# A transformer tower on one core: the end of attention and the first feed-forward batches interleaved in another order

## The chip, the cores and the metric

The kernel runs on one core of a Trainium2 chip. The metric is the device time of one launch in microseconds (us). Median before: 1196.58 us of 3 runs (1196.14 to 1199.88). Engines are called PE (TensorE, matmul), DVE (VectorE), ACT (ScalarE), POOL (GpSimd) and SP (SyncE, which here only issues DMAs). Each runs its own instructions in order and waits on semaphores.

## The reference

Sixteen sequences of 512 tokens, 192 wide, pass three layers (cut from the reference):

```python
h = tok_layer(x, wte, W_proj, ln_w, ln_b, W_val, W_out, trace0)   # 16 x 512 x 192
h = h + attention(layernorm(h), w_qkv, w_out)   # 12 heads of 16, keys are also the values
h = h + ffn(layernorm(h), w_fc, b_fc, w_proj, b_proj, alpha_e, alpha_r)

# attention
q, k, v = split(x @ w_qkv);  p = softmax(q k^T * 192**-0.5);  out = (p k) @ w_out
# ffn: the weights are first multiplied by mixing masks made of alpha_e (3) x alpha_r (3)
W0 = w_fc * C0;  b0 = b_fc * c0b;  W1 = w_proj * C1;  b1 = b_proj * c1b
out = gelu_tanh(x @ W0^T + b0) @ W1^T + b1      # 192 -> 768 -> 192
```

## The kernel before

All is written by hand: each engine has its own Python function that lists its instructions in order, and a dozen tables of step numbers (`VALUES_AT`, `OUT_AT`, `SPLIT_AT`, ...) say at which step of a batch an operation stands. Nothing is scheduled automatically. B = 16 batches (0 to 15). Most matmuls are in float32 parts: a value is split into a high part (rounded) and a low part (the difference), and products of parts are summed.

**Attention.** `sequence(b, par, ...)` exists once for each engine and handles batch b in 24 steps. At each step PE makes two score matmuls (`scores`), ACT takes their exponential (`exp`), and at the five steps of `VALUES_AT` PE multiplies four steps' exponentials with the keys (`values`, two halves of 8 matmuls, i = 0 and 1; the sixth, u = 5, stands at step 2 of the next batch). PE's score matmuls wait until the exponential two steps before has been taken; two score buffers exist. `o_copy(b, par, g)` (ACT) moves a third of the heads' result out of PSUM. The softmax sums go out to memory and back so as to be spread over partitions (`store_sums`, `load_small` on SP), are inverted on DVE (`reciprocals`), go out again (`store_recip`) and come back broadcast (`load_wide`). POOL then multiplies (`divide`), ACT rounds to the high part (`a_high`, at the two steps of `SPLIT_AT`), POOL makes the low part (`low`), PE multiplies with the output weights (`out_tiles`, at `OUT_AT`, 12 matmuls each), ACT copies to `y` (`y_copy`), SP stores it (`store_y`). All that from the sums on is done for batch b-1 while batch b runs. `move_up` moves half of the heads of batch b to other partitions by four small DMAs; `o_copy(.., 2)` of the same batch waits for them.

In the last batch (b = 15, `last=True`) there is no next batch, so DVE has no maxima to take and instead does what is left of the mixing of the feed-forward weights: `mix` (nine in all, five of them here) and `mix_end`, at steps 0 to 4 in DVE's list, ahead of `reciprocals(14)`. After that: `ffn_sums`, `ffn_statistics`, `ffn_variances`, `ffn_normalise` for feed-forward batch 0. POOL, after its part of batch 15, splits the mixed weights (`w0_hi`, `w0_lo`, `w1c`), and SP then copies them by seven DMAs into `w0c`.

**Feed-forward.** For batch n: SP loads the two summands (`load_sums`), DVE adds them and takes mean and variance, POOL the reciprocal root (`ffn_deviations`), DVE normalises, PE transposes (`ffn_transpose`), ACT and DVE split into parts (`ffn_high`, `ffn_low`), PE makes six products (`up`, 5 matmuls each), ACT two gelus each, POOL the low part (`low_act`), PE 4 x 12 matmuls (`down`), DVE adds (`result`), SP stores. `up` of batch n is interleaved with the transposes of n+1 and followed by `down` of n-1. Batches 0 and 1 stand ahead of a loop over the rest.

What is left of attention batch 15 is done inside feed-forward batch 0: `attention_gpsimd_end` (POOL, ahead of its first `low_act`), `attention_scalar_end` and `attention_scalar_last` (ACT, after its second and fourth pair of gelus), `attention_tensor_end` (PE, 24 matmuls, after its fourth `up`), `attention_sync_end` (SP).

## Time and profile before

| | |
|---|---|
| median of 3 runs | 1196.58 us |
| the profiled execution's own time | 1195.85 us |
| its span, first to last instruction | 1194.1 us |
| PE busy | 1077.3 us (90%) |
| DVE busy | 833.8 us (70%) |
| ACT busy | 705.4 us (59%) |
| POOL busy | 536.4 us (45%) |
| mean granted TensorE clock | 0.960 |

Read it by time: the token layer takes the first part, attention runs to about 923 us, the feed-forward part from there to the end. The granted clock is given as a share of 2.4 GHz: 1.00 is 2.4 GHz, 0.50 is 1.2 GHz, and a value between is a stretch that holds both.

### The profile page before, as it was taken

What the parts mean: (1) busy time and instruction counts of PE and PEld (TensorE: products, weight loads), DVE (VectorE), ACT (ScalarE), POOL (GpSimd) and SP (SyncE); (2) the same over time, 40 slices, a digit from 0 to 9 for tenths busy, and PEclk for the clock granted to TensorE, in tenths of its full rate; (3) what the DMA queues carried; (4) which work ended last, traced back from release to release, by engine and by line L of the source; (5) the groups of instructions that cost most, each with busy time, mean ns of one, the idle gap of its engine ahead of it and who ended that gap; (6) DMA issues with size and microseconds to landing.
All of it is one profiled execution on the core that took longest, in us unless ns stands there. A gap on an engine that the chain in (4) does not pass through costs nothing.

```text
span 1194.1 us, 21589 instructions
## 1 busy us (share of the span) xinstructions
PE 1077.3 (90%) x6156; PEld 614.8 (51%) x6156; DVE 833.8 (70%) x1869; ACT 705.4 (59%) x961; POOL 536.4 (45%) x539
## 2 busy tenths in 40 slices
PE   2788678999999999999999999999887399999998
PEld 0787423334344344344344344343232289999998
DVE  3894586787877877877877877878781356666662
ACT  0564214776767667677767767666576265555552
POOL 7760551332514514424424325224005287777773
PEclk9899867999999999999999999999998699999999
DMA  8325563335444444444444444433311422222211
GB/s 191 84 66 163 136 199 111 97 112 139 121 123 139 124 122 129 124 126 132 117 136 133 115 134 121 114 109 113 91 47 38 119 80 80 79 79 79 79 53 41
DMA packets 111522, 131.21 MB, mean 110 GB/s; under 512 B 21217, under 2 KB 90592, under 8 KB 111472
## 3 DMA queue, kind: packets, MB, share of 16 engines
q1 hardware_dynamic: 107920, 123.92, 35.8%
q0 software_dynamic: 3072, 6.30, 2.0%
q10 hardware_dynamic: 480, 0.39, 0.2%
q8 instruction: 24, 0.39, 0.1%
q14 instruction: 26, 0.21, 0.1%
HBM read 80.57 MB, written 44.86 MB: 105 GB/s over the span
## 4 chain that ended last, share of the span: by engine, by line
PE 65%; DVE 15%; DMA 6%; issue 6%; SPq 4%; POOL 2%; ACT 2%; DVEq 0%; POOLq 0%; ACTq 0%
PE ps L1388 12%; PE ps L1346 11%; PE ps L1375 9%; PE ps L1694 8%; DVE mx L1219 8%; PE ps L1704 6%; PE ps L1330 4%; DMA recip_one<-recip_d 3%; PE ps L1706 3%; PE ps L1322 3%; SPq L698 3%; PE ps L1397 2%; DMA wout_s<-wout 1%; PE ps L676 1%; PE ps L1338 1%
## 5 line engine op out<-in xcount | busy, mean ns | idle before, releaser
L1219 DVE TENSOR_REDUCE mx<-ps 128x1 f32<-128x512 f32 x768 | 494.0, 684 | 139.7 <-PE ps L1346 136.9
L1082 ACT ACTIVATE wide<-ps 128x1024 f32<-128x1024 f32 x384 | 379.8, 1021 | 82.3 <-PE ps L1375 81.1
L1388 PE MATMUL ps<-wide,kaug 128*32 128x512 f32 x1536 | 196.8, 610 | 0.0
L1346 PE MATMUL ps<-k_even,q_even 96*128 96x512 bf16 x384 | 145.3, 403 | 15.0 <-DVE mx L1219 11.2
L1346 PE MATMUL ps<-wide 96*128 96x512 bf16 x384 | 138.4, 386 | 15.1 <-DVE mx L1219 6.7
L933 POOL TENSOR_TENSOR rest<-x,part 128x512 f32<-128x512 f32 x45 | 52.1, 1158 | 188.7 <-ACT part L1049 180.0
L1620 ACT ACTIVATE wide<-ps,b 128x512 f32<-128x512 f32 x96 | 66.7, 695 | 110.0 <-PE ps L1694 110.0
L1588 POOL TENSOR_TENSOR act_lo<-wide,act_hi 128x512 fp32r<-128x512 f32 x96 | 122.1, 1305 | 3.8 <-ACT act_hi L1623 3.7
L1375 PE MATMUL ps<-wide 98*128 98x512 bf16 x384 | 113.9, 385 | 9.5 <-ACT wide L1082 9.2
L1375 PE MATMUL ps<-q_even,k_even 98*128 98x512 bf16 x384 | 114.7, 384 | 2.6 <-ACT wide L1082 2.2
L1704 PE MATMUL ps<-w1c,act_hi 128*128 128x384 f32 x384 | 110.9, 360 | 0.0
L1346 PEld LDWEIGHTS ps<-k_even,q_even 96*128 96x128 bf16 x384 | 35.7, 97 | 122.1 <-DVE mx L1219 101.7
L1346 PEld LDWEIGHTS ps<-wide 96*128 96x128 bf16 x384 | 35.5, 97 | 120.1 <-DVE mx L1219 93.0
L1706 PE MATMUL ps<-w1c,act_lo 128*128 128x192 f32 x384 | 96.9, 252 | 0.0
L927 POOL TENSOR_TENSOR mroom<-ve,half 128x2 f32<-128x2 f32 x32 | 22.3, 697 | 155.6 <-DVE ve L1200 155.6
L1388 PEld LDWEIGHTS ps<-wide,kaug 128*32 128x32 f32 x1536 | 35.8, 109 | 87.3 <-issue 86.2
L918 POOL TENSOR_TENSOR o_pair<-o_pair,recip_pair 128x512 f32<-128x512 f32 x15 | 19.1, 1272 | 132.0 <-DMA recip_one<-recip_d 132.0
L1706 PEld LDWEIGHTS ps<-w1c,act_lo 128*128 128x128 f32 x384 | 73.3, 191 | 0.7
L1694 PE MATMUL ps<-lx_or_zc,w0c 128*128 128x512 f32 x240 | 61.9, 410 | 11.7 <-DMA w0c<-w_lo 11.7
L1704 PEld LDWEIGHTS ps<-w1c,act_hi 128*128 128x128 f32 x384 | 72.0, 188 | 0.7
L320 POOL DMA_INDIRECT tok<-wte,idx x64 | 60.9, 952 | 20.3 <-issue 19.2
L1623 ACT ACTIVATE act_hi<-ps,b 128x512 fp32r<-128x512 f32 x96 | 66.3, 690 | 0.0
(196 smaller groups left out, 1700.2 us busy)
## 6 DMA issues: line engine op xcount, KB each, us to landing
wide<-parts_d SPq DMA_DIRECT2D x288, 64.0 KB, 2.8
parts_d<-part SPq DMA_DIRECT2D x45, 384.0 KB, 2.7
q_even<-parts_d SPq DMA_DIRECT2D x144, 64.0 KB, 2.7
k_even<-parts_d SPq DMA_DIRECT2D x138, 64.0 KB, 2.6
lnx_d<-wide SPq DMA_DIRECT2D x16, 384.0 KB, 5.1
h_d<-h SPq DMA_DIRECT2D x16, 384.0 KB, 2.9
y_d<-y SPq DMA_DIRECT2D x16, 384.0 KB, 2.8
rstd_b<-rstd_d SPq DMA_DIRECT2D x16, 256.0 KB, 3.5
```

Source lines behind the costliest of these rows:

```text
L320: pool.indirect_dma_start(out=tok[:, t, :], out_offset=None, in_=wte, in_offset=bass.IndirectOffsetOnAxis(ap=idx[:, t:t + 1], axis=0)).the ...
L1082: act.activation(E[:, u % 2, s % 4, :, :], ps[:, 2 * (s % 2):2 * (s % 2) + 2, :], ACT.Exp, scale=SCALE).then_inc(a_exp, 1)
L1219: dve.tensor_reduce(mx[:, k % NT, k // NT:k // NT + 1], ps[:, 4 + k % 2, :], AX_X, ALU.max, negate=True).then_inc(v_mx, 1)
L1346: pe.matmul(ps[:, 4 + k % 2, :], qs[par][0:ST, h, t * P:(t + 1) * P], ks[par][0:ST, h, :], start=True, stop=True).then_inc(t_mx, 1)
L1375: last = pe.matmul(ps[:, 2 * (s % 2) + i, :], ks[par][0:ROWS, h, t * P:(t + 1) * P], qs[par][0:ROWS, h, :], start=True, stop=True)
L1388: last = pe.matmul(ps[32 * j:32 * j + 32, 6, :], kaug[par][:, t, 4 * (u // 2) + j, :], E[:, u % 2, j, i, :], start=(t == 0), stop=(t == NT ...
L1588: pool.tensor_tensor(act_lo[k][:, m, :], act_s[k][:, m, :], act_hi[k][:, m, :].bitcast(F32), ALU.subtract).then_inc(f_lo, 1)
L1620: act.activation(act_s[k][:, m, :], bank, ACT.Gelu_apprx_tanh, bias=b0[:, m:m + 1]).then_inc(f_act, 1)
L1623: act.activation(act_hi[k][:, m, :], bank, ACT.Gelu_apprx_tanh, bias=b0[:, m:m + 1]).then_inc(f_act, 1)
L1694: last = pe.matmul(ps[:, (2 * k + m) % 4, :], w0c[:, w, m * P:(m + 1) * P], zc[k][:, z_part, :], start=(j == 0), stop=(j == len(USES) - 1))
L1704: pe.matmul(bank, act_hi[k][:, m, t * P:(t + 1) * P], w1c[:, m, :, :].rearrange("p a e -> p (a e)"), start=(m == 0), stop=False)
L1706: last = pe.matmul(bank[:, 0:D], act_lo[k][:, m, t * P:(t + 1) * P], w1c[:, m, 0, :], start=False, stop=(m == HC - 1))
```

## The change

No arithmetic is added or left out. The order is changed on all five engines, and one buffer (`act_lo0`) moves.

- Last attention batch, PE: the two halves of `values` stand at successive steps instead of in one; `out_tiles` of batch 14 at steps 21 and 23 instead of 18 and 21; the transposes of feed-forward batch 0 at steps 13 and 14 instead of after the batch.
- ACT: the steps of `o_copy`, `a_high` (17, 18 instead of 13, 16) and `y_copy` follow; `ffn_high` of batch 0 comes after the exponentials of steps 15 and 16.
- DVE: `mix` 4, 5, 6, then sums, statistics and variance of feed-forward batch 0, then `reciprocals(14)`, normalise, then `mix` 7, 8 and `mix_end`. `reciprocals(15)` stands between the variance and the normalise of feed-forward batch 1.
- POOL: the reciprocal root of feed-forward batch 0 ahead of its part of batch 15; `attention_gpsimd_end` after `low_act` of batch 0.
- SP: the seven `w0c` DMAs ahead of `move_up(15)`; the loads of feed-forward batches 1 and 2 ahead of the last sums.
- `attention_tensor_end`, `attention_scalar_end` and `attention_scalar_last` stand after feed-forward batch 1, ahead of the loop. `act_lo0` lies over `part2` and what follows it, and no longer over buffers that the end of attention still reads.

```diff
-MIX_AT = (0, 1, 2, 3, 4)
+VALUES_LAST = (5, 9, 13, 18, 21)
+TRANSPOSE_AT = (13, 14)
+SPLIT_LAST = (17, 18)
+OUT_LAST = (21, 23)
...
-        act_lo = [over("act_lo0", [P, HC, S], F32R, places["kaug0"] + HC * S * 4),
+        act_lo = [over("act_lo0", [P, HC, S], F32R, places["part2"]),
...
+        def load_w0(sp):
+            sp.wait_ge(p_w0, 2)
+            sp.wait_ge(p_w0c, 1)
+            for to, at, r, of, frm, n in W0_PIECES:
+                part_w = (w0_hi, w0_lo)[r]
+                sp.dma_start(w0c[at:at + n, to, :].bitcast(F32), part_w[frm:frm + n, of, :].bitcast(F32)).then_inc(d_w0c, 16)
...
                 store_sums(b, par, 1)
+                if last:
+                    load_w0(sp)
                 move_up(b, par)
...
             sequence(B - 1, 1, far=False, ahead=False, front=False, last=True)
+            sp.wait_ge(t_pv, 6 * B - 1)
+            sp.wait_ge(d_h0, 16 * B)
+            load_sums(sp, 1, 1)
+            load_sums(sp, 2, 0)
             store_sums(B - 1, 1, 2)
             load_small(B - 1)
             store_recip(B - 1)
-            sp.wait_ge(p_w0, 2)
-            sp.wait_ge(p_w0c, 1)
-            for to, at, r, of, frm, n in W0_PIECES:
...
             sequence(B - 2, 0, far=False, ahead=False, front=False)
+            ffn_deviations(pool, 0)
             sequence(B - 1, 1, far=False, ahead=False, front=False)
...
-            sequence(B - 1, 1, ahead=False, front=False, last=True)
+            for ij in (4, 5, 6):
+                mix(dve, ij)
             dve.wait_ge(t_kt, 2 * B)
             ffn_sums(dve, 0, 0)
             ffn_statistics(dve, 0, 0)
             ffn_variances(dve, 0)
+            reciprocals(B - 2)
             ffn_normalise(dve, 0, 0)
-            reciprocals(B - 1)
+            for ij in (7, 8):
+                mix(dve, ij)
+            mix_end(dve)
             ffn_low(dve, 0, 0)
...
+                        if last:
+                            if s - i in VALUES_LAST:
+                                values(b, par, VALUES_LAST.index(s - i), i)
+                            if s - i == LAST_VALUES_AT:
+                                values(b - 1, 1 - par, 5, i)
+                            continue
...
+                    if last and s in TRANSPOSE_AT:
+                        ffn_transpose(pe, 0, TRANSPOSE_AT.index(s))
...
             for i in range(2):
+                pe.wait_ge(f_res, 3 + i)
                 for t in range(2):
...
             residual(0, 0)
             ffn_deviations(pool, 1)
+            sequence(0, 0)
             attention_gpsimd_end(pool)
-            sequence(0, 0)
             sequence(1, 1)
...
+            sums_reciprocals(dve, B - 1)
             ffn_normalise(dve, 1, 1)
             sequence(0, 0, first=True)
             sequence(1, 1)
+            dve.wait_ge(d_y, 16 * B)
...
             sequence(0, 0, first=True)
+            sequence(1, 1)
+            attention_tensor_end(pe)
             pe.wait_ge(a_y, 2 * B)
-            sequence(1, 1)
```

SP's queue around the weights (`w0c`), before: the rows from `store_sums(15, .., 1)` (line 752) to the loads of feed-forward batches 1 and 2 (line 638).

```order
L752 DMA sums_d<-o_one 4x512 [waits a_o]
L757 DMA o_pair<-o_one 16x512 [waits d_sums0]
L757 DMA o_pair<-o_one 16x512 x3
L781 DMA y_d<-y 128x768 [waits a_y]
L752 DMA sums_d<-o_one 4x512 [waits a_o]
L763 DMA sums<-sums_d 128x48 [waits d_sums1,d_sums2,d_sums0,d_rc]
L769 DMA recip_d<-sums 128x48 [waits v_rc,d_wide]
L888 DMA w0c<-w_hi 96x768 [waits p_w0c,p_w0]
L888 DMA w0c<-w_hi 32x768
L888 DMA w0c<-w_lo 96x768
```

The same place of the changed kernel, whose line numbers are its own (701 to 786 for 698 to 776):

```order
L762 DMA sums_d<-o_one 4x512 [waits a_o]
L709 DMA w0c<-w_hi 96x768 [waits p_w0c,p_w0]
L709 DMA w0c<-w_hi 32x768
L709 DMA w0c<-w_lo 96x768
L709 DMA w0c<-w_lo 32x768
L709 DMA w0c<-w_hi 64x768 x2
L709 DMA w0c<-w_lo 64x768
L767 DMA o_pair<-o_one 16x512 [waits d_sums0]
L767 DMA o_pair<-o_one 16x512 x3
L791 DMA y_d<-y 128x768 [waits a_y]
L641 DMA wide<-h_d 128x768 [waits d_h0,t_pv]
L641 DMA wide<-y_d 128x768
```

The weights' DMAs stand ahead of the four of `move_up(15)` and of the store of `y`; the last sums of batch 15 no longer stand between.

PE's order from the end of attention into feed-forward batch 0, before (line 1388 is `values`, 676 the transposes, 1694 `up`, 1545 the output products of batch 15):

```order
L1388 MATMUL ps<-wide,kaug 32x512 [waits a_exp]
L1388 MATMUL ps<-wide,kaug 32x512 x7
L676 MATMUL ps<-ident,x 128x128 [waits f_z]
L676 MATMUL ps<-ident,x 128x128 x3
L676 MATMUL ps<-ident,x 64x128 x4
L1694 MATMUL ps<-lx_or_zc,w0c 128x512 [waits f_zl,p_w1c,d_w0c]
L1694 MATMUL ps<-lx_or_zc,w0c 128x512 x19
L1545 MATMUL ps<-wout_c,atc 128x192 [waits p_al,a_y,a_o]
L1545 MATMUL ps<-wout_c,atc 128x192 x23
L1694 MATMUL ps<-lx_or_zc,w0c 128x512 [waits f_act]
```

Now (1399 is `values`, 1710 `up`, 679 the transposes; the output products are line 1563):

```order
L1399 MATMUL ps<-wide,kaug 32x512 [waits a_exp]
L1399 MATMUL ps<-wide,kaug 32x512 x7
L1710 MATMUL ps<-lx_or_zc,w0c 128x512 [waits f_zl,p_w1c,d_w0c]
L1710 MATMUL ps<-lx_or_zc,w0c 128x512 x19
L1710 MATMUL ps<-lx_or_zc,w0c 128x512 [waits f_act]
L1710 MATMUL ps<-lx_or_zc,w0c 128x512 x4
L679 MATMUL ps<-ident,x 128x128 [waits f_zl,f_z]
```

and, at the end of `down` of batch 0, just ahead of the loop:

```order
L1722 MATMUL ps<-w1c,act_lo_54 128x192
L1563 MATMUL ps<-wout_c,atc 128x192 [waits p_al,f_res,a_y,a_o]
L1563 MATMUL ps<-wout_c,atc 128x192 x11
L1563 MATMUL ps<-wout_c,atc 128x192 [waits f_res]
L1563 MATMUL ps<-wout_c,atc 128x192 x11
L1742 UNCONDITIONAL_BRANCH [waits a_y]
```

The transposes have left the end of attention, and the 24 output products have gone from between the fourth and the fifth `up` to behind both first batches.

## Rows read from the trace of the kernel before

**Rows 1.** Windows: us; each engine's busy us (instructions); PE clock; DMA share; GB/s
```profile
890.00:900.00 10.00, 8.07 (x40) 1.77 (x44) 7.54 (x21) 7.70 (x9) 0.00 (x0) 0.83 0.10 32
...
930.00:940.00 10.00, 4.56 (x11) 3.59 (x12) 0.00 (x0) 1.27 (x2) 0.00 (x0) 0.50 0.90 234
...
1000.00:1040.00 40.00, 40.00 (x237) 36.49 (x236) 26.91 (x72) 19.67 (x36) 28.30 (x31) 1.00 0.21 69
```

**Rows 2.** Timeline of PE: start us, us, engine, line, form, [idle before <- releaser]
```profile
887.05 1.92 PE L1388 MATMUL ps<-wide,kaug 128*32 128x512 f32 x16
...
893.27 3.28 PE L1388 MATMUL ps<-wide,kaug 128*32 128x512 f32 x16
...
913.23 1.58 PE L1397 MATMUL ps<-wout_c,atc 128*128 128x192 f32 x12
...
935.44 7.19 PE L1694 MATMUL ps<-lx_or_zc,w0c 128*128 128x512 f32 x20 [11.66 <-DMA w0c<-w_lo]
952.57 5.24 PE L1545 MATMUL ps<-wout_c,atc 128*128 128x192 f32 x24 [9.94 <-POOL atc L1026]
...
958.85 1.03 PE L676 MATMUL ps<-ident,x 128*128 128x128 f32 x8
...
962.33 6.07 PE L1694 MATMUL ps<-zc,w0c 128*128 128x512 f32 x25 [1.28 <-issue]
```

**Rows 3.** Chain that ended last: start us, us, what
```profile
897.43 6.05 DMA recip_one<-recip_d
...
977.67 5.86 PE ps L1694 x25
```

**Rows 4.** Timeline of ACT
```profile
881.32 2.85 ACT L1082 ACTIVATE wide<-ps 128x1024 f32<-128x1024 f32 x3 [1.32 <-PE ps L1375]
...
889.55 4.85 ACT L1082 ACTIVATE wide<-ps 128x1024 f32<-128x1024 f32 x5 [0.82 <-PE ps L1375]
...
904.91 0.62 ACT L1100 CAST atc<-o_pair 128x512 fp32r<-128x512 f32 x1 [4.92 <-POOL o_pair L918]
```

**Rows 5.** Timeline of DVE
```profile
885.96 0.52 DVE L196 TENSOR_SCALAR c<-c,a 96x576 f32<-96x576 f32 x1
...
891.25 1.75 DVE L208 TENSOR_TENSOR w<-w,c 96x1536 f32<-96x1536 f32 x1
...
894.66 0.45 DVE L1235 RECIPROCAL sums<-sums 128x48 f32<-128x48 f32 x1
895.03 0.90 DVE L645 TENSOR_TENSOR x<-rest 128x768 f32<-128x768 f32 x1
...
921.21 1.25 DVE L667 TENSOR_SCALAR x<-x,mv,rstd 128x192 f32<-128x192 f32 x4 [23.50 <-POOL rstd L661]
...
943.53 0.96 DVE L645 TENSOR_TENSOR wide<-wide 128x768 f32<-128x768 f32 x1 [14.97 <-DMA wide<-y_d]
...
947.41 5.13 DVE L667 TENSOR_SCALAR x<-wide,mv,rstd 128x192 f32<-128x192 f32 x4 [1.13 <-POOL rstd L661]
```

**Rows 6.** Timeline of SP's DMA issues: start us, us, line, what
```profile
887.33 0.32 SPq L763 DMA_DIRECT2D sums<-sums_d  x1
...
914.56 2.48 SPq L757 DMA_DIRECT2D o_pair<-o_one  x4
...
927.80 1.18 SPq L888 DMA_DIRECT2D w0c<-w_hi  x2
```

**Rows 7.** Timeline of POOL
```profile
909.25 1.27 POOL L910 TENSOR_TENSOR atc<-o_one,atc 128x512 fp32r<-128x512 f32 x1 [1.93 <-ACT atc L1100]
...
912.00 3.46 POOL L1007 TENSOR_TENSOR w_lo<-w,w_hi 96x1536 fp32r<-96x1536 f32 x1
915.52 0.74 POOL L1011 MEMSET w0c<- 64x768 f32 x1
```

**Rows 8.** DMA issues of 918 to 945: KB each, us to landing
```profile
wide<-y_d SPq DMA_DIRECT2D x1, 384.0 KB, 9.3
```

**Rows 9.** Page, costliest groups: line, form, count | busy us, mean ns | idle before
```profile
L1588 POOL TENSOR_TENSOR act_lo<-wide,act_hi 128x512 fp32r<-128x512 f32 x96 | 122.1, 1305 | 3.8 <-ACT act_hi L1623 3.7
```

More of the change, by code:

```diff
@@ L1110, in sequence @@
                         m_copy(b, 1)
-                    if s == LAST_VALUES_AT and not first:
+                    if s == LAST_VALUES_AT + last and not first:
                         o_copy(b - 1, 1 - par, 2)
+                    if last and s - 2 in TRANSPOSE_AT:
+                        if s - 2 == TRANSPOSE_AT[0]:
+                            act.wait_ge(t_pr, 3 * B)
+                        ffn_high(act, 0, 0, TRANSPOSE_AT.index(s - 2))
                     if s in H0_AT and ahead:
@@ L1120, in sequence @@
                         lnx_high(b + 4, par, HIGH_AT.index(s))
-                    if s in SPLIT_AT and not first:
-                        a_high(b - 1, 1 - par, SPLIT_AT.index(s))
-                    if s in OUT_AT and not first:
-                        y_copy(b - 1, OUT_AT.index(s))
+                    if s in (SPLIT_LAST if last else SPLIT_AT) and not first:
+                        a_high(b - 1, 1 - par, (SPLIT_LAST if last else SPLIT_AT).index(s))
+                    if s in (OUT_LAST if last else OUT_AT) and not first:
+                        y_copy(b - 1, (OUT_LAST if last else OUT_AT).index(s))
                     if s == EARLY_MAX_AT and not last:
@@ L1172, in attention_scalar @@
             o_copy(B - 1, 1, 2)
-            act.wait_ge(t_pr, 3 * B)
-            for c in range(2):
-                ffn_high(act, 0, 0, c)
         def attention_scalar_end(act):
@@ L1231, in split_max, with sequence @@
                                   ALU.subtract).then_inc(v_mp, 1)
-            def reciprocals(n):
-                wait_apart(dve, d_small, 16 * n + 16, passed)
-                dve.reciprocal(sums[:, :], sums[:, :]).then_inc(v_rc, 1)
-            def sequence(b, par, first=False, ahead=True, front=True, last=False):
+            def sequence(b, par, first=False, ahead=True, front=True):
                 k = 0
@@ L1241, in sequence @@
                     for place in range(5):
-                        if place == 0 and s == SPLIT_MAX_AT and not last:
+                        if place == 0 and s == SPLIT_MAX_AT:
                             split_max(b + 1, 0)
@@ L1252, in sequence @@
                                 reciprocals(b - 1)
-                            if s in MIX_AT and last:
-                                mix(dve, 4 + MIX_AT.index(s))
-                                if s == MIX_AT[-1]:
-                                    mix_end(dve)
-                        if not last:
-                            for _ in range(counts[place]):
-                                maxima(b + 1, k)
-                                k += 1
-                if not last:
-                    split_max(b + 1, 1)
+                        for _ in range(counts[place]):
+                            maxima(b + 1, k)
+                            k += 1
+                split_max(b + 1, 1)
             dve.wait_ge(c_m, 7)
@@ L1457, in sequence @@
                         project(b + 2, par, c, 1)
-                    if s in OUT_AT and not first:
-                        i = OUT_AT.index(s)
+                    if s in (OUT_LAST if last else OUT_AT) and not first:
+                        i = (OUT_LAST if last else OUT_AT).index(s)
                         if i == 0 and front:
@@ L1534, in attention_tensor @@
                 values(B - 1, 1, 5, i)
-            for i in range(2):
-                ffn_transpose(pe, 0, i)
         def attention_tensor_end(pe):
@@ L1715, in sequence @@
                     up(n, k, m)
-                    if first and m == 3:
-                        attention_tensor_end(pe)
                 if not first:
```

35 lines of the change are left out of this document (16 added, 19 removed).

## The prediction

> **What bounds the kernel now.** I read the windows first. From 1000 us on PE is busy for 40.00 of 40 us at the full clock [rows 1]: the feed-forward loop is bound by PE, so whatever brings its start forward brings the end forward by as much. The chain that ended last has the loop's first `up` at 977.67 [rows 3]. The change touches the 96 us ahead of it, where PE is not the bound: 8.07 of 10 us in 890 to 900, and 4.56 of 10 us at half clock in 930 to 940 [rows 1].
>
> PE's timeline shows the two large holes there: 11.66 us until the weights `w0c` land, ending at 935.44, and 9.94 us until POOL's low part of batch 15's heads is there, ending at 952.57 [rows 2]. A third is seen on ACT: 4.92 us at 904.91, where `a_high(14)` waits for `divide(14)` [rows 4]. The chain passes there too, through the broadcast of the reciprocals, 6.05 us from 897.43 [rows 3]; its start is `reciprocals(14)` at 894.66, directly behind the mixing of the weights [rows 5], though the load it needs was issued at 887.33 [rows 6].
>
> **The change, part by part.** All times are of the profiled execution (own time 1195.85 us, 0.73 below the median 1196.58; the span of 1194.1 lies inside it).
>
> *Reciprocals of batch 14.* Three `mix` now end at 885.96, where the fourth began [rows 5]. Then come sum, statistics and variance of feed-forward batch 0: 2.75 us (from 943.53 to 946.28, which is 947.41 less 1.13 of idle [rows 5]), to 888.7. `reciprocals(14)` needs the load issued at 887.33, here some 0.5 later because the last `values(14)` now ends a step later: I take 889.6, 5.1 sooner than 894.66. From there to the landed broadcast it was 8.82 us (894.66 to 903.48 [rows 3, 5]): 898.4, and with a POOL operation of 1.27 [rows 7] 899.7. The stall of 4.92 goes. What is late next is not this: normalise (1.25) and then `mix` 7, 8 and `mix_end` (8.7 us, from 885.96 to 894.66 [rows 5]) end at about 900, while POOL wants the mixed weights only after `low(14)`, below.
>
> *When `a_high(14)` is done.* ACT's first exponential starts at 881.32, and five in a row take 4.85, so 0.97 each [rows 4]. To the end of step 18: 19 exponentials 18.4, and seven copies (two `ffn_high`, two `a_high`, two `o_copy`, one of the maxima) at the 0.62 of the one shown [rows 4], 4.3; together 22.7, to 904.0. To it come ACT's waits for PE. A full `values` took 1.92 us and ACT had waited 0.82 when it came through [rows 2, 4]; halves spread it, but transposes of 1.03 in all [rows 2] come in at steps 13 and 14. Between nothing and 4 us (five times 0.82) I take 2: 906.0. The cover of the transposes is ACT's own work; where they stand PE is the later of the two for two steps, which the 2 us contain.
>
> *Weights.* Before, from the start of `low(14, 1)` at 909.25 to the end of the memset at 916.26, POOL needed 7.0 [rows 7]. It starts at once behind `a_high`: 913.0. From the first of SP's seven issues to the first `up`, the copies took 935.44 - 927.80 = 7.6 us [rows 2, 6]. In the queue nothing else large is under way. So the first `up` starts at 920.6 instead of 935.44: **14.8 sooner.** PE's attention work ends before that: ahead of 918 even if clocked low.
>
> *What is queued behind the weights.* On SP, `move_up(15)` (2.48 us [rows 6]) now stands behind a wait for POOL and seven issues of about 0.6 (1.18 for two [rows 6]), so it ends at about 919.8. Behind it in turn: ACT's last `o_copy`, and behind that the gelus; they run from about 923.5, and only the fifth `up` needs the first. The first four take 7.19 at the half clock [rows 2], to 927.7, so this wait is hidden. The fifth ends at about 929.
>
> *Loads of feed-forward batch 1.* Issued by about 920.9 (a store of `y` and two issues behind `move_up`). Before, the second took 9.3 us to land [rows 8] behind the broadcasts and the weights. At the 234 GB/s of 930 to 940 [rows 1] the store and the two loads, 1.15 MB, need 4.9, and with batch 2's loads beside them 1.9 MB need 8.2. I take 6.6 out of 4.9 to 9.3: 927.5. Then 2.75 to the variance, 1.13 to the root [rows 5]: 931.4. `reciprocals(15)` stands between; its sums go out and back behind those loads, and I estimate them at 931, so they cost nothing, with up to 3 us if they lag. The normalise took 1.25 alone and 5.13 beside POOL operations [rows 5]; now POOL has six `low_act` of 1.305 [rows 9] to make at exactly that time. I take the row it is nearest to, 5.13: transposes start at 936.5 instead of 958.85. That is 15.9 us after the first `up` instead of 23.4: **7.5 more.** The Trainium skill (SBUF — State Buffer, "Who interferes with whom") says that VectorE and GpSimd share one port pair, that a two-port VectorE operation waits until the other's instruction is over, and that order of issue decides who blocks; four operations each behind one `low_act` would be 5.2, and the trace's 5.13 agrees with it. The same section speaks against one more place: `mix_end`, with two inputs in SBUF, now lies beside `divide(14)`, and could hold it by one instruction, 1.75; that is inside the 4 us that `divide` has to spare.
>
> *Clock.* PE stands idle from 929 to 936.5. After 11.66 us of idle it ran 20 matmuls in 7.19, against 25 in 6.07 at full clock [rows 2]: the transposes and the sixth `up` will be at half clock. From transposes to `up(1, 0)` it was 3.48 (958.85 to 962.33 [rows 2]); I add **1.0** (between 0 and 3.5): 941.0.
>
> *Batch 1 and the output products.* From `up(1, 0)` to the loop it was 962.33 to 977.67, 15.3 [rows 2, 3]: 956.3. The 24 output products come on top here. Twelve took 1.58 at full clock, 24 took 5.24 at half clock [rows 2]; PE has just been dense for 15 us, so 3.1. The branch to the loop then waits for `y`, 0.7 (one copy of 0.62 [rows 4] and its signals). **3.8 back:** loop at 960.1. Their inputs: `divide(15)` and `low(15)` are four POOL operations of 1.27 [rows 7] around two ACT copies after the last gelu at about 951; they end near 954, covered by `down(0)`; without that cover each us counts.
>
> *Sum.* 14.8 + 7.5 - 1.0 - 3.8 = **17.5** (977.67 to 960.1). 1195.85 - 17.5 = 1178.3; as a median 0.7 more: 1179.0.
>
> **Rivals.**
> - *It goes better.* The loads land after 4.9 (1.7 less), the normalise finds gaps between the `low_act` (3.88 less): 17.5 + 5.6 = 23, so 1173.5. For it: the queue is emptier than before. Against: POOL's six operations wait for exactly the root that also frees the normalise.
> - *Half clock or POOL order eats part.* PE fell to half clock in 890 to 900 before (0.83 over the window, a `values` 3.28 instead of 1.92 [rows 1, 2]). If it does so again ahead of step 18, `a_high(14)` is 2 to 3 later; `reciprocals(15)` may lag 3. Later, POOL makes `low_act` of batch 1 only from 954, six of 1.305 [rows 9], then the root for batch 3 at about 963 and the normalise to 965, while PE wants that batch at 966: one us to spare, and up to 3 to lose. Together some 5: 1184.
> - *Slower than before.* The wait for POOL now stands at the head of SP's queue, and `move_up(15)`, ACT's gelus and the loads of batches 1 and 2 stand behind it. Each us by which the weights are late moves all of it by one. The gain is gone when the memset ends at 913.0 + 17.5 = 930.5; slower by over 0.3% from 934 on. It would have to come from `reciprocals(14)` behind the sum for feed-forward batch 0, that is, from a late load of that batch. But before, the same sum started at once behind the reciprocals, at 895.03 [rows 5], so it lands by 895 at the latest; that makes the reciprocals 3 later than before and the end still 9 sooner. 1200 would need a delay not seen.
> - *No effect:* if the loop were not bound by PE, the gain would be waited away in it. 40.00 of 40 us says otherwise [rows 1].
>
> The Trainium skill (TensorE: Matmul & The Clock Gate, "What's actually happening") says that throttled is the default state and activity releases it. By this rule the thinner stretch of steps 15 to 20, where ACT has four extra copies and PE little, would put PE at 1.2 GHz; the second rival has that case, and no row of before has these steps in their new order.
>
> **Numbers.** The forecast, 1175.5 to 1182.5: 0.58. Better: 0.15. Part eaten, to 1191: 0.20. No effect: 0.03. Slower: 0.04. The range 1174 to 1187 leaves out about 0.1 of the better cases' low side and the late end of the second rival, with the last two: under 0.2. 0.3%, 3.6 us, is about what a measurement of this kernel tells from no change. Faster 0.93, same 0.03, slower 0.04.
>
> **What the changed profile would show.** Reciprocals of 14 near 889.6, no wait of ACT for `divide`; w0_lo ended near 912 and the first `up` at 920.6; the last transposes before `up(0, 5)` at 936.5, behind a normalise of about 5 us; 24 output products in about 3.1 ahead of a loop start near 960; from there 14 batches as before. Wrong would be: the weights later than 915 (ACT's waits mis-sized), the normalise waiting for `reciprocals(15)`, or PE with holes in the loop's first turn.

## The result and the profile after

| | before | changed |
|---|---|---|
| median of 4 runs | 1198.23 us (1196.14 to 1200.96) | 1178.27 us (1176.83 to 1179.07) |
| ratio | | 0.9832, 95% interval 0.9812 to 0.9853 |
| the profiled execution's own time | 1195.85 us | 1176.83 us |
| its span | 1194.1 us | 1175.1 us |
| mean granted TensorE clock | 0.960 | 0.968 |

The changed kernel is faster by 1.7%. In the profiled pair the difference is 19.0 us. Both traces run alike up to the fourth `mix`: DVE starts it at 879.79 now and at 879.98 before. So the stages can be laid beside each other with a shift of 0.2 us at most.

**PE.** The timeline of PE after, with the columns of [rows 2]: start us, us, engine, line, form, and idle before with its releaser. Lines are those of the changed kernel (1399 `values`, 679 transposes, 1408 output products of batch 14, 1710 `up`, 1563 output products of batch 15).

```profile
897.25 0.66 PE L679 MATMUL ps<-ident,x 128*128 128x128 f32 x4
...
912.65 1.67 PE L1408 MATMUL ps<-wout_c,atc 128*128 128x192 f32 x12
...
920.91 8.27 PE L1710 MATMUL ps<-lx_or_zc,w0c 128*128 128x512 f32 x25 [4.73 <-DMA w0c<-w_lo]
934.85 1.97 PE L679 MATMUL ps<-ident,x 128*128 128x128 f32 x8 [5.67 <-DVE x L670]
936.47 2.48 PE L1710 MATMUL ps<-lx_or_zc,w0c 128*128 128x512 f32 x5
938.75 6.29 PE L1710 MATMUL ps<-zc,w0c 128*128 128x512 f32 x25
...
954.15 1.50 PE L1563 MATMUL ps<-wout_c,atc 128*128 128x192 f32 x12
955.96 1.59 PE L1563 MATMUL ps<-wout_c,atc 128*128 128x192 f32 x12 [0.31 <-DVE h L1669]
958.42 6.09 PE L1710 MATMUL ps<-lx_or_zc,w0c 128*128 128x512 f32 x25 [0.87 <-ACT y L1199]
```

The wait for the weights is 4.73 us instead of 11.66 and ends 14.5 us sooner. The 9.94 us in front of the output products is gone; a wait of 5.67 us for the normalise of batch 1 stands instead. The loop starts at 958.42 instead of 977.67, **19.25 sooner**, and from there to the end it is 216.7 us against 216.4. (977.67 is the chain's start; the timeline, in which back-to-back matmuls overlap a little, has 977.51. 958.42 stands in both.) The products of batch 15, 5.24 us at half clock in [rows 2], are 3.09 in two pieces.

**Windows**, with the columns of [rows 1] (busy us and instructions of PE, PE's weight loads, DVE, ACT, POOL; then the granted clock, DMA share, GB/s):

```profile
890.00:900.00 10.00, 8.63 (x56) 2.47 (x55) 9.93 (x27) 8.12 (x9) 1.66 (x1) 1.00 0.17 57
...
920.00:930.00 10.00, 8.27 (x25) 6.24 (x25) 3.09 (x12) 7.53 (x12) 1.29 (x2) 0.71 0.62 208
930.00:940.00 10.00, 5.15 (x18) 4.30 (x19) 7.95 (x12) 2.65 (x5) 5.91 (x5) 0.66 0.50 126
...
1000.00:1040.00 40.00, 40.00 (x231) 35.82 (x230) 23.59 (x66) 22.32 (x40) 29.43 (x31) 1.00 0.26 88
```

890 to 900 is now at the full clock (2.4 GHz) where it was 0.83. From 890 on, the half clock (1.2 GHz) appears only in and behind the two remaining waits. The loop is dense as before, 40.00 of 40.

**The side of the weights.** POOL's timeline, which answers to [rows 7]: the two `divide(14)`, the two `low(14)`, the split of the weights and the memset, then the root of batch 1 and its `low_act`:

```profile
898.34 2.13 POOL L928 TENSOR_TENSOR o_pair<-o_pair,recip_pair 128x512 f32<-128x512 f32 x1 [8.75 <-DMA recip_one<-recip_d]
900.44 1.45 POOL L928 TENSOR_TENSOR o_one<-o_one,recip_one 128x512 f32<-128x512 f32 x1
904.74 1.28 POOL L920 TENSOR_TENSOR atc<-o_pair,atc 128x512 fp32r<-128x512 f32 x1 [2.85 <-ACT atc L1110]
...
912.44 0.74 POOL L1022 MEMSET w0c<- 64x768 f32 x1
...
928.71 1.02 POOL L664 TENSOR_TENSOR rstd<-ve,half 128x4 f32<-128x4 f32 x1 [9.43 <-DVE ve L660]
929.70 6.22 POOL L1604 TENSOR_TENSOR act_lo<-wide,act_hi 128x512 fp32r<-128x512 f32 x5
```

and SP's issues, which answer to [rows 6]:

```profile
913.25 1.23 SPq L709 DMA_DIRECT2D w0c<-w_hi  x2
...
917.75 2.49 SPq L767 DMA_DIRECT2D o_pair<-o_one  x4
...
921.38 0.49 SPq L641 DMA_DIRECT2D wide<-y_d  x1
```

Read these two together with [rows 6, 7]. POOL has the weights ready at 913.18; before it had them at 916.26, so it is only 3.1 us sooner. But SP issues them at 913.25, where before it came to them at 927.80, 11.5 us after they were ready, since the last sums of batch 15 stood ahead in its queue. Of the 14.5 us, 3.1 come from POOL and 11.4 from the place in SP's list; the copies take 7.66 against 7.64. The prediction had the time right without saying this.

**The side of batch 1.** DVE's timeline, which answers to [rows 5]: the reciprocals of batch 14, `mix_end`, then sum, reciprocals of batch 15 and normalise of batch 1:

```profile
889.60 0.45 DVE L1203 RECIPROCAL sums<-sums 128x48 f32<-128x48 f32 x1 [1.10 <-DMA sums<-sums_d]
...
898.00 1.35 DVE L212 TENSOR_TENSOR w<-w,c 128x1152 f32<-128x1152 f32 x1
899.27 1.23 DVE L213 TENSOR_TENSOR b<-b,c0b 128x6 f32<-128x6 f32 x1
...
925.87 0.96 DVE L648 TENSOR_TENSOR wide<-wide 128x768 f32<-128x768 f32 x1 [21.91 <-DMA wide<-y_d]
...
929.56 0.45 DVE L1203 RECIPROCAL sums<-sums 128x48 f32<-128x48 f32 x1 [0.94 <-DMA sums<-sums_d]
929.93 4.86 DVE L670 TENSOR_SCALAR x<-wide,mv,rstd 128x192 f32<-128x192 f32 x4
```

The chain that ended last, which answers to [rows 3]: it goes from SP's issues over a store of 8 KB, its way back, the reciprocals and the normalise to PE.

```profile
922.93 4.73 DMA sums_d<-o_one
927.74 1.80 DMA sums<-sums_d
929.60 0.34 issue
929.93 4.87 DVE x L670 x4
```

That the chain passes through the small store says little by itself: POOL's root for batch 1 was ready at 929.73 (POOL's rows above), so without the reciprocals the normalise would have started 0.2 sooner.

### The profile page after: what moved, and what is told of

The parts are those of the page before. It is cut to its first block, busy times and chain, and to the rows that moved or that the text cites. A ratio compares the mean times of both kernels' runs of the same rounds, so it can differ in the third digit from the quotient of the medians.

```text
span 1175.1 us, 21591 instructions
## 1 busy us (share of the span) xinstructions
PE 1075.9 (92%) x6156; PEld 613.7 (52%) x6156; DVE 841.0 (72%) x1869; ACT 704.8 (60%) x961; POOL 537.5 (46%) x539
## 4 chain that ended last, share of the span: by engine, by line
PE 63%; DVE 12%; DMA 6%; SPq 5%; issue 3%; POOL 2%; ACT 2%; DVEq 0%; POOLq 0%; ACTq 0%
PE ps L1399 11%; PE ps L1357 11%; PE ps L1386 10%; PE ps L1710 9%; DVE mx L1236 8%; PE ps L1720 6%; PE ps L1341 3%; DMA recip_one<-recip_d 3%; SPq L701 3%; PE ps L1333 3%; PE ps L1722 3%; PE ps L1408 2%; PE ps L679 1%; PE ps L1349 1%; ACT wide L1092 1%
## 5 line engine op out<-in xcount | busy, mean ns | idle before, releaser
L323 POOL DMA_INDIRECT tok<-wte,idx x64 | 61.1, 955 | 20.1 <-issue 19.2
```

Source lines behind the costliest of these rows:

```text
L323: pool.indirect_dma_start(out=tok[:, t, :], out_offset=None, in_=wte, in_offset=bass.IndirectOffsetOnAxis(ap=idx[:, t:t + 1], axis=0)).the ...
```

## The experiments

Several executions of one kernel reach the last attention batch some us apart. I therefore compare the stages from a point ahead of all the edits: the start of the fourth `mix` on DVE (879.79 in the changed kernel's trace). All numbers are us after that, by the timeline of one profiled execution each; "loop" is the loop's first `up`.

| kernel | first `up` | transposes of 1 | `up(1, 0)` | loop | against |
|---|---|---|---|---|---|
| before | 55.46 | 78.87 | 82.35 | 97.53 | |
| changed | 41.12 | 55.06 | 58.96 | 78.63 | before -18.90 |
| changed, run again | 41.13 | 55.53 | 59.42 | 79.10 | changed +0.47 |
| products in batch 0 | 41.39 | 71.42 | 74.90 | 90.09 | changed +11.46 |
| products late alone | 55.65 | 72.68 | 76.57 | 96.28 | before -1.25 |
| SP's order alone | 51.18 | 76.04 | 79.52 | 94.71 | before -2.82 |
| mixing all first | 45.40 | 59.31 | 63.21 | 83.20 | changed +4.57 |
| `values` whole | 42.11 | 56.43 | 60.33 | 80.01 | changed +1.38 |
| POOL after the normalise | 41.09 | 51.49 | 54.27 | 76.40 | changed -2.23 |
| loads sooner | 41.14 | 53.24 | 57.13 | 76.81 | changed -1.82 |
| both of these | 40.90 | 49.43 | 52.87 | 74.23 | changed -4.40 |
| and the root of 2 sooner | 40.83 | 49.33 | 52.45 | 73.79 | changed -4.84 |

The 18.90 are the 19.25 from above, less the 0.19 by which the fourth `mix` itself is sooner and the 0.16 between chain and timeline. The changed kernel's repeat says how far such a number can be trusted: about 0.5, as far as one repeat can say. The diffs below are cut to the lines that say what was moved; the lines that vanish at the old place, and renamed PSUM banks or buffers, are left out. What was expected of the repeat:

> The changed kernel once more, in the same five rounds as the others: ratio to before 0.983 as measured first (about 1178); its spread says what the others' differences are worth.

It took 1175.36 us (1173.63 to 1184.83), ratio 0.9846 (0.9807 to 0.9884), with nearly the same stages. The six times spread over 11 us, so differences of a few us between the kernels below are read from the stages, and the times alone don't show them.

**The output products back in batch 0.**

```diff
 # POOL
-            sequence(0, 0)
             attention_gpsimd_end(pool)
+            sequence(0, 0)
 # ACT, in batch 0
+                    if first and m == 1:
+                        attention_scalar_end(act)
+                    if first and m == 3:
+                        attention_scalar_last(act)
 # PE, in batch 0
+                    if first and m == 3:
+                        attention_tensor_end(pe)
```

> The changed kernel with one part undone: the 24 output products of attention batch 15 (and POOL's and ACT's work for them) stand inside feed-forward batch 0 again, after the fourth up. Theory A (the two parts need each other: the earlier weights bring the first up forward, but with the products in batch 0 PE then waits for the reciprocals of batch 15, which did not move as much): first up at 920.9 as in the changed kernel; broadcast of the reciprocals landed near 940, the products 5.2 after it (945), at half clock, loop start at about 970.4 against 958.4, so 12 us slower than the changed kernel, about 1189, ratio to before 0.993. Rival B (the gain is the weights' alone): PE gets the products back for their own 4.3 us and the loop starts within 2 us of the changed kernel's, about 1177.

1189.54 us (1188.71 to 1190.61), ratio 0.9946 (0.9927 to 0.9964). The loop is 11.46 later than in the changed kernel. PE's timeline of this run has the first `up` in its new place, and behind it the wait of before, grown:

```profile
921.65 7.12 PE L1711 MATMUL ps<-lx_or_zc,w0c 128*128 128x512 f32 x20 [5.00 <-DMA w0c<-w_lo]
945.38 5.28 PE L1562 MATMUL ps<-wout_c,atc 128*128 128x192 f32 x24 [16.61 <-POOL atc L1036]
```

So the weights sooner, without the products later, gain 7.4 of 18.9 (18.90 less 11.46): the rest is waited away, 16.61 us instead of 9.94, since the heads of batch 15 come no sooner. The normalise of batch 1 is instructive here. POOL waits for the broadcast at that time, and the same four operations that took 4.86 are short:

```profile
930.56 1.25 DVE L670 TENSOR_SCALAR x<-wide,mv,rstd 128x192 f32<-128x192 f32 x4 [0.38 <-POOL rstd L664]
```

**The output products late, all else as before.** The edit is that of the change for `attention_tensor_end`, `attention_scalar_end`, `attention_scalar_last` and `attention_gpsimd_end`, with `act_lo0` moved, PE's new wait (`f_res`), DVE's new wait for `y` and the loads of batch 3 one place further up, on the kernel before:

```diff
 # PE
+            sequence(1, 1)
+            attention_tensor_end(pe)
             pe.wait_ge(a_y, 2 * B)
-            sequence(1, 1)
```

> The kernel before with one part of the change alone: the output products of batch 15 behind feed-forward batch 1 (with POOL's, ACT's, SP's and DVE's order for it and act_lo0's new place). All of attention batch 15 and the weights as before. Theory A: first up at 935.4 as before; PE then waits for the normalise of batch 1, whose loads land at 943.5 behind the weights, transposes at 952.5 instead of 958.9; half clock there costs 0.4; products 4.3 on top; loop at about 976.1 against 977.7, so 1.6 us faster than before, ratio 0.9985. With e1 it shows that the parts alone bring 7 and 2 of 19 us. Rival B (the wait of 9.94 ahead of the products was the larger part): 6 us faster or more, ratio 0.995 or less.

1196.25 us (1190.52 to 1199.36, 10 runs), ratio 0.9995 (0.9977 to 1.0014); by the stages the loop is 1.3 sooner. The transposes of batch 1 come 6.2 sooner, behind a wait of 8.78 us for the normalise; up(1, 0) 5.8 sooner; and 24 products with their wait for `y` take most of it back ahead of the loop. Alone, this part is nothing that the measurement can tell.

**SP's order alone.**

```diff
                 store_sums(b, par, 1)
+                if last:
+                    load_w0(sp)
                 move_up(b, par)
```

(and the seven issues taken from behind `store_recip(15)`, on the kernel before)

> The kernel before with one edit: SP issues the seven DMAs of the weights ahead of the move of batch 15 and not behind its last sums. In the kernel before POOL had the weights ready at 916.26 and SP issued them at 927.80, 11.5 us later. Theory A (SP's place only uncovers the next wait, since the low part of the transposed batch 0 stands behind reciprocals(15) on DVE): weights land near 924, the first up begins near 931 instead of 935.4, about 4 sooner, and the products and the loop follow by about 4: ratio near 0.9965. Rival B: the weights were the only wait, the first up begins near 924.5, the loop is about 11 sooner, ratio near 0.991.

1194.05 us (1187.93 to 1197.8, 12 runs), ratio 0.9979 (0.9956 to 1.0001), an interval that just holds 1. SP issues the weights at 915.37; with the 7.6 us that the copies took before, I estimate them landed at 923. But PE starts only behind DVE:

```profile
921.61 1.09 PE L676 MATMUL ps<-ident,x 128*128 128x128 f32 x8
929.80 7.64 PE L1698 MATMUL ps<-lx_or_zc,w0c 128*128 128x512 f32 x20 [7.10 <-DVE lx_or_zc L690]
948.78 4.86 PE L1549 MATMUL ps<-wout_c,atc 128*128 128x192 f32 x24 [11.33 <-POOL atc L1030]
```

and DVE's own timeline names what it waited for:

```profile
927.95 0.45 DVE L1239 RECIPROCAL sums<-sums 128x48 f32<-128x48 f32 x1 [6.46 <-DMA sums<-sums_d]
928.32 1.34 DVE L690 TENSOR_TENSOR lx_or_zc<-ps,lx_or_zc 128x512 fp32r<-128x512 f32 x2
```

ACT's high part of batch 0, which the low part needs, is late too. It stands behind `o_copy`, and that waits for `move_up(15)`, which now waits for the weights' issues:

```profile
924.29 1.06 ACT L684 CAST lx_or_zc<-ps 128x512 fp32r<-128x512 f32 x2
```

Theory A holds: the first `up` gains 4.3 (55.46 to 51.18) and not 11. The wait for the heads of batch 15 grows from 9.94 to 11.33, so that the loop gains 2.8. So by this trace SP's place could be worth something near 11 only with two other parts of the change: `reciprocals(15)` out of the way of `ffn_low`, and the transposes of batch 0 with their splitting inside the attention batch. Neither was run alone together with SP's order.

These three runs say where the 18.9 come from. Everything but the late products gives 7.4; the late products alone 1.3; the two together are 8.7, and 10.2 us arise only when both are there, because each removes the wait into which the other's gain would go.

**The mixing all ahead of the reciprocals.**

```diff
-            for ij in (4, 5, 6):
+            for ij in (4, 5, 6, 7, 8):
                 mix(dve, ij)
+            mix_end(dve)
+            reciprocals(B - 2)
             dve.wait_ge(t_kt, 2 * B)
```

> The changed kernel with DVE's order of the last attention batch as before: all five mixes and mix_end ahead of reciprocals(14), then the sum and normalise of feed-forward batch 0. Theory A (with a_high moved to steps 17 and 18 the reciprocals have slack, and what counts is the normalise that the transposes at step 13 wait for): reciprocals(14) at 894.5, broadcast landed at 903.3, ACT does not wait for divide; normalise ends at 899.8, PE waits at step 13 until then (now 897.3), first up near 923.2, loop 2.4 us later, about 1179 to 1180. Rival B (the mixing ahead of the reciprocals was the cost, through the stall of ACT for divide): 5 us later, ACT idle 4 to 5 us ahead of a_high, about 1182.

1183.54 us (1183.17 to 1184.1), ratio 0.9891 (0.9874 to 0.9909). The fourth `mix` starts at 882.51 here, 2.7 later than in the changed kernel; the loop, at 965.71, is 7.3 later, so the edit costs 4.6. The path is Theory A's, the size is nearer to B's. ACT did not wait for `divide`: the second `divide(14)` was done at 908.91 (907.64 and 1.27) and `a_high(14)` came at 911.04, behind ACT's own exponentials. What was late is the normalise of batch 0, for which the transposes now stand at step 13 on PE, as A had it:

```profile
902.67 0.66 PE L679 MATMUL ps<-ident,x 128*128 128x128 f32 x4 [2.62 <-DVE x L670]
903.16 0.87 PE L1384 MATMUL ps<-wide 98*128 98x512 bf16 x2
903.96 1.93 PE L1397 MATMUL ps<-wide,kaug 128*32 128x512 f32 x8
```

2.62 us of waiting, and then the half clock, which A had left out: eight matmuls of `values` take 1.93 instead of 1.06 (896.25 to 897.31 in the changed kernel), and the windows name the clock.

```profile
905.00:910.00 5.00, 3.52 (x19) 1.25 (x12) 0.69 (x1) 2.74 (x5) 2.49 (x2) 0.82 0.04 15
910.00:915.00 5.00, 5.00 (x23) 0.85 (x22) 0.68 (x1) 4.11 (x6) 3.10 (x3) 0.66 0.00 0
```

In the changed kernel the clock is 1.00 from 890 to 915. ACT's timeline has both parts, as its waits for PE's score matmuls:

```profile
904.07 1.02 ACT L1092 ACTIVATE wide<-ps 128x1024 f32<-128x1024 f32 x1 [3.85 <-PE ps L1384]
907.36 1.02 ACT L1092 ACTIVATE wide<-ps 128x1024 f32<-128x1024 f32 x1 [2.26 <-PE ps L1384]
```

In the changed kernel the same two are 0.88 and 0.96. The first is 3.0 us longer, by the wait for the transposes, the second 1.3, in the stretch at half clock; together they are the 4.3 us by which the first `up` is later. The run also shows the price of moving the transposes into the batch: they make the score matmuls behind them wait for DVE. It does not show that the wait brought the half clock, since the run with the loads of batch 1 sooner (below) has the half clock in these steps without such a wait.

**`values` whole instead of in halves.**

```diff
-                            if s - i in VALUES_LAST:
-                                values(b, par, VALUES_LAST.index(s - i), i)
+                            if s in VALUES_LAST:
+                                values(b, par, VALUES_LAST.index(s), i)
```

> The changed kernel with the two halves of each values in one step again (at the same first steps). Theory A (ACT waits for PE some 0.4 more at each, and only those ahead of a_high at step 18 count): a_high of batch 14 ends about 1 us later than 906.1, first up near 921.9, 1 us slower than the changed kernel, hard to tell in the time but seen in the trace. Rival B (without the split PE's density falls and it goes to half clock ahead of step 18, as in the kernel before): 3 us slower or more, granted clock under 1.00 in 890 to 906.

1178.81 us (1174.4 to 1184.04), ratio 0.9863 (0.9829 to 0.9897). POOL's root of batch 0 starts 3.8 sooner in this execution (884.79 and 888.58), the loop 2.4 (955.99), so the edit costs about 1.4, of which 1.0 is there at the first `up`. The clock was 0.66 in 905 to 910 and one `values` took its half-clock time:

```profile
905.57 3.23 PE L1399 MATMUL ps<-wide,kaug 128*32 128x512 f32 x16 [0.77 <-ACT o_one L1104]
```

That is where Theory A had the size; rival B's half clock comes at 905.57, too late to hold back `a_high(14)`. By the stages the halves are worth 1 to 1.4 us, which is two to three times the difference of the two executions of the changed kernel. The medians of this kernel and of the changed one run beside it differ by 3.5 us, with intervals that overlap.

**POOL waits for the normalise.** The one question about size that the prediction had left to the nearest row was the normalise beside POOL, 1.25 or 5.13.

```diff
             ffn_deviations(pool, 1)
+            pool.wait_ge(f_z, 2 * NT)
             sequence(0, 0)
```

> The changed kernel with one wait more: POOL starts low_act of feed-forward batch 0 only when DVE has normalised batch 1. Theory A (the normalise of 4.86 us is slow because each of its four operations waits for one of POOL's): normalise takes about 1.2, transposes start at 931.2 instead of 934.9, PE is not back at half clock there, loop start about 4 us sooner (954.4), about 1173. Rival B (the normalise is slow for another reason, for instance the writes of the loads into the same memory): normalise stays at 4.9 and the kernel is the same or, with POOL 5 us later, up to 1 us slower.

1178.28 us (1176.41 to 1179.42), ratio 0.9846 (0.9825 to 0.9866). DVE and POOL in this run:

```profile
932.50 1.15 DVE L670 TENSOR_SCALAR x<-wide,mv,rstd 128x192 f32<-128x192 f32 x4
...
942.96 2.34 DVE L670 TENSOR_SCALAR x<-x,mv,rstd 128x192 f32<-128x192 f32 x4 [2.23 <-POOL rstd L664]
```

```profile
933.73 8.23 POOL L1604 TENSOR_TENSOR act_lo<-wide,act_hi 128x512 fp32r<-128x512 f32 x6 [1.37 <-DVE x L670]
```

The normalise takes 1.15 instead of 4.86: the 3.7 us come from the `low_act` that POOL makes beside it, since the edit moves nothing else there. The transposes come 3.6 sooner and `up(1, 0)` 4.7, as it follows them by 2.78 instead of 3.90 us: PE had waited only 2.06 us and the transposes ran in 1.09 instead of 1.97. But 2.2 is left at the loop. POOL makes its six `low_act` later, and the root of batch 2 stands behind them: PE waits 1.88 for its transposes, where the changed kernel waits 0.16, and more `up` run at the low clock (7.01 for 25). Half of the gain is given back there. In this execution more goes in the loop's first turn, where the changed kernel needs 6.09:

```profile
958.61 7.64 PE L1711 MATMUL ps<-lx_or_zc,w0c 128*128 128x512 f32 x25 [0.88 <-ACT y L1199]
```

From the loop's start to the end it is 218.2 us instead of 216.7, so 0.7 is left of the expected 4, and the median is that of the changed kernel (1178.27). Whether the low clock at the loop's start comes from the edit or with the execution, one trace can't say. Where a wait is put in, what is queued behind it has to be priced too.

**Loads of batch 1 sooner.**

```diff
                 store_sums(b, par, 1)
+                move_up(b, par)
                 if last:
                     load_w0(sp)
-                move_up(b, par)
+                    sp.wait_ge(t_pv, 6 * B - 1)
+                    sp.wait_ge(d_h0, 16 * B)
+                    load_sums(sp, 1, 1)
 # DVE
-            sums_reciprocals(dve, B - 1)
             ffn_normalise(dve, 1, 1)
+            sums_reciprocals(dve, B - 1)
```

> The changed kernel with SP's queue in another order: move_up(15) ahead of the weights, the loads of feed-forward batch 1 directly behind the weights; and DVE normalises batch 1 ahead of reciprocals(15). Theory A (after the weights the loads of batch 1 set the transposes of batch 1): weights as before at 920.9, loads landed near 923, root at 926.9, normalise slow again (4.9) to 931.8, transposes at 931.8 instead of 934.9, 3 us faster than the changed kernel, about 1174. Rival B (DMA bandwidth: the loads only take their share from the weights): first up later by 1 to 2 and no gain. Rival C: reciprocals(15) is now late for the output products, PE waits ahead of them, and the gain is given back there.

1176.19 us (1170.70 to 1176.57), ratio 0.9817 (0.9782 to 0.9851). `move_up` fits in the time in which SP waits for POOL, and the loads follow directly behind the weights:

```profile
919.70 0.45 SPq L641 DMA_DIRECT2D wide<-y_d  x1
```

```profile
925.36 0.96 DVE L648 TENSOR_TENSOR wide<-wide 128x768 f32<-128x768 f32 x1 [20.08 <-DMA wide<-y_d]
```

By the fourth `mix` (881.10 here) the load is issued 3.0 us sooner than in the changed kernel, as meant, but the loop starts only 1.8 sooner where Theory A had 3. The load takes 5.7 us to land instead of 4.5, with the weights still under way. This is rival B in part: the bandwidth is shared, but the loads pay and not the weights, as the first `up` stays where it was (41.14 and 41.12). Rival C did not come: PE waits 0.30 us in the output products, as in the changed kernel.

This trace shows something else. PE's order up to here is that of the changed kernel, its waits are too (0.69 and 0.80 us against 0.68 and 0.80), and yet it falls to the half clock, 0.70 in 905 to 910:

```profile
904.75 1.94 PE L1399 MATMUL ps<-wide,kaug 128*32 128x512 f32 x8
```

The second group of output products of batch 14 comes 1.2 later by it. The weights don't, since ACT came to both `a_high(14)` without waiting for the slower matmuls.

**Both.** The two edits together.

> e4's order and e3's wait of POOL together. Theory A: normalise 1.2 us to about 928.2, before PE has done its fifth up at 929.2, so PE does not wait for it at all, transposes at 929.2 instead of 934.9 and at full clock: 6 us faster than the changed kernel, about 1171. If both act on the same wait and do not add, only as much as the larger of e3 and e4 (4 us).

1174.02 us (1169.87 to 1174.63), ratio 0.9807 (0.9773 to 0.984). The loop is 4.4 sooner instead of the expected 6, about the sum of the two alone (2.2 and 1.8). PE no longer waits for the transposes of batch 1, but for those of batch 2:

```profile
929.55 1.04 PE L679 MATMUL ps<-ident,x 128*128 128x128 f32 x8
...
941.13 1.09 PE L679 MATMUL ps<-ident,x 128*128 128x128 f32 x8 [2.05 <-DVE x L670]
```

**And the root of batch 2 ahead of the sixth `low_act`.**

```diff
                 for m in range(HC):
+                    if early and m == 5:
+                        ffn_deviations(pool, n + 2)
                     low_act(n, k, m)
```

> The kernel of the run before it (loads of batch 1 sooner, POOL made to wait for the normalise, reciprocals(15) behind it), and on POOL the reciprocal root of feed-forward batch 2 ahead of the sixth low_act of batch 0 instead of behind it. There the variance of batch 2 was ready at 936.53 and the root began at 937.70, behind the six low_act. Theory A (the 2.05 us that PE then waited for the transposes of batch 2 is POOL's order): the root begins about 1.2 sooner, at once behind the variance, PE's wait falls to about 0.9, the loop starts about 5.6 sooner than in the changed kernel where it was 4.4, and the time is near 1.2 below that kernel's. Rival B: the normalise of batch 2 then lies beside the sixth low_act and stretches from 2.3 to 4 or more, and nothing is gained against the run before.

1172.4 us (1171.24 to 1177.95), ratio 0.9822 (0.9795 to 0.9848). DVE and POOL:

```profile
936.91 3.03 DVE L670 TENSOR_SCALAR x<-x,mv,rstd 128x192 f32<-128x192 f32 x4 [1.12 <-POOL rstd L664]
```

```profile
935.87 1.01 POOL L664 TENSOR_TENSOR rstd<-ve,half 128x4 f32<-128x4 f32 x1
```

After the fourth `mix` (879.43 here) the root starts 1.1 sooner (56.4 against 57.6), as Theory A had it; the normalise stretches from 2.33 to 3.03 beside the sixth `low_act`, as B had it, and PE's wait is 2.02 where it was 2.05. The loop's 0.4 is inside the repeat's 0.5. Both theories are half right and the edit can't be told from nothing. This kernel and the one ahead of it have the lowest medians measured, 1172.4 and 1174.02; but their times overlap with those of the changed kernel run again (1175.36), so that they beat it is likely by the stages (4.4 and 4.8 us) and not shown by the times.

## Why the prediction held

Its forecast of the loop's start was 960.1 and it came at 958.42. By its own steps:

| step | forecast | measured |
|---|---|---|
| reciprocals of 14 | 889.6 | 889.60 |
| broadcast landed, `divide` starts | 898.4 | 898.34 |
| second `a_high(14)` done | 906.0 | 906.09 |
| memset done | 913.0 | 913.18 |
| first `up` | 920.6 | 920.91 |
| loads of 1 landed, sum starts | 927.5 | 925.87 |
| normalise of 1 | 5.13 us | 4.86 us |
| transposes of 1 | 936.5 | 934.85 |
| from them to `up(1, 0)` | 4.5 us | 3.90 us |
| `up(1, 0)` to the products | 15.3 us | 15.40 us |
| products and wait for `y` | 3.8 us | 4.27 us |

- *The weights* (14.8 forecast, 14.5 measured): the path reciprocals, broadcast, `a_high`, POOL, SP is the measured one. The end of `a_high(14)`, 906.09 for 906.0, is met by two errors that cancel: ACT waited 3.15 us for PE and not 2 (0.40, 0.51, 0.40, 0.88 and 0.96), and its 19 exponentials and seven copies took 21.8 and not 22.7. ACT's stall for `divide` is gone, as forecast. The contention at `mix_end` that the text feared was there: the first `divide` took 2.13 instead of 1.26, and POOL then still waited 2.85 for ACT. It was hidden, as said. What the prediction didn't separate is that 11.4 of the 14.5 are SP's order, and that they hang on DVE's order and the early transposes too, as the trace of the run with SP's order alone says.
- *The loads of batch 1* are the term that was mis-sized: 6.6 us from issue to landing taken between 4.9 and 9.3, about 4.5 measured (921.38 to 925.87; 5.0 from the 920.9 at which the text had them issued). The lower bound by bytes, 4.9, was the right one; the broadcasts of the reciprocals, beside which the 9.3 was read, now come behind the loads. The reciprocals of batch 15, which the prediction had hidden at 931 with up to 3 us if they lag, came at 929.56 and cost the 0.2 named above.
- *The normalise beside POOL*: 5.13 taken from the nearest row, 4.86 measured, 1.15 to 1.25 in the runs where POOL stood idle. The Trainium skill (SBUF — State Buffer, "Who interferes with whom") has VectorE and GpSimd share a port pair, and where a VectorE operation uses both ports, the later one is blocked for the other's whole instruction; four operations of 0.3 us that become four times about 1.25, one `low_act` each, agree with it.
- *Clock*: 1.0 added for the half clock, 0.42 measured (3.90 less 3.48). The `up` ahead of it were at half clock too, 25 in 8.27 instead of about 6.1, hidden by the wait behind them.
- *The output products*: 3.8 taken, 4.27 measured; 0.31 of it is a wait for a PSUM buffer (`f_res`) that the edit adds and that the text didn't price, and `y` took 0.87 instead of 0.7.
- *Sum*: 17.5, less 0.3 at the weights, plus 2.0 at the loads and the normalise (7.5 forecast, 9.5 measured), plus 0.6 at the clock, less 0.6 at the products and the `up` ahead of them, is 19.2. The time of the profiled execution is 1176.83 against 1178.3, the median 1178.27 against 1179.0. That the median is met within 0.7 is in part luck: the forecast took 1196.58 less 17.5 and 1196.58 rose to 1198.23 with the fourth launch of the kernel before, so that the medians are 20.0 apart.
- *The rivals.* "Better" happened in part: the loads, 1.6 of its 1.7, but not the gaps between the `low_act`. "Half clock ahead of step 18" did not happen in the two executions of the changed kernel that were profiled (1.00 from 890 to 915), and did in the run with the mixing first. In the run with the loads sooner, with the same order on PE, it came at 904.75, when it cost the weights nothing; so the prediction was right to keep this rival open, and its absence here is partly chance. The Trainium skill (TensorE: Matmul & The Clock Gate, "What's actually happening"), which was weighed there, makes the throttled state the default, by which the prediction had the thinner stretch of steps 15 to 20 at 1.2 GHz. The traces go both ways: 1.00 there in the changed kernel, and 0.70 in 905 to 910 in the run with the loads sooner. POOL's root for batch 3 came at 960.13, sooner than the 963 of the text, and cost nothing, as PE took that batch's transposes at 964.35 without a wait. "Slower" would have needed the memset at 930.5 and it was done at 913.18.

## What to carry to other kernels

When a transfer lands late, compare when its data were ready with when its issue ran: here 11.5 us lay between the two, and the issuing queue's order was what held the transfer; moved alone it still gave only 4.3 at the first `up`, since the next wait stood close behind. Two waits in a row on one engine hide each other: taking one away gave 7.4 us, the other 1.3, both 18.9, so price such edits together, and after each ask which wait comes next. Where two engines work beside each other on SBUF, take the operation's time from a row with the same neighbour, not from the row where it stands alone. And compare stages from a point ahead of every edit: a point inside the stretch that changes moves with the edit or with the clock, 1.2 us in one run here.

## What the runs showed of the hardware

- A store of 8 KB behind four loads of 384 KB in SP's queue took 4.73 us to land in the changed kernel; in the kernel before, with nothing large ahead of it, the same store took 1.78 (923.43 to 925.21). A small transfer on a critical path may be worth issuing ahead of bulk; here 0.2 us hung on it.
- Contention of DVE and POOL goes both ways and isn't in proportion: a DVE operation on 128x6 took 1.23 us beside a POOL operation where it otherwise takes 0.15, and the POOL operation of 1.26 took 2.13.
- In the last attention batch, PE's clock fell in some executions and not in others of the same order on PE: 1.00 from 890 to 915 in the changed kernel, 0.96 and 0.70 in the two windows of 5 us from 900 in the run with the loads sooner, with no wait of PE above 0.80 us there ahead of the fall. In the run with the mixing first, a wait of 2.62 us stands ahead of 0.82 and 0.66; that it was the cause is not shown.
- The switch of ACT from exponential to gelu cost 1.28 us, the table load, with the first gelu 0.02 behind it. The Trainium skill (ScalarE: Activation LUTs, "What ACT_TABLE_LOAD costs") gives the same load and a drain of about 1.38 beside it; in this trace there is no second gap. ACT had waited 6.84 us just ahead of the copy before the load, so a drain may have had nothing to do; that is not shown.
